# Graph convolution and routed experts on one core: four operand buffers, f16 row transposes, part of the shared tiles in split f16, and second results through a table by token

### What does this kernel compute?

```python
# x: (8, 1024, 128), adj: (1024, 1024)
x = x + gnn(layernorm(x), adj, ...)      # adjacency product, 128->256, batchnorm, relu, 256->128, batchnorm
y = layernorm(x)
shared = gelu(y @ W1s + b1s) @ W2s + b2s                 # 128 -> 512 -> 128
rw = softmax(y @ Wr)                                     # 8 experts
topw, topi = top_k(rw, 2); topw = topw / sum(topw)
mask = sum(one_hot(topi, 8) * topw[..., None], axis=-2)
h = gelu(einsum('bsd,edf->bsef', y, W1p) + b1p)
priv = einsum('bsef,efd->bsed', h, W2p) + b2p
out = x + shared + einsum('bsed,bse->bsd', priv, mask)
```

### What was edited?

- The routed tiles' split operands get four buffers (`hb_hi`, `hb_lo`), and their PSUM banks four (banks 4 to 7). `cut_high` waits for the product of tile g - 4, the product for the result of g - 4.
- The rows that are scattered are already split into f16 high and low parts; these are now transposed (eight f16 transposes for a tile of 512 rows, in place of four in f32), and one ScalarE copy takes both. VectorE makes the low parts of both halves; GpSimd made those of the first half.
- Shared tiles 0 to 5 keep the f32 second product (`whole_down`) and are laid between the routing steps, from the first tile of the first half on. Tiles 6 to 15 use three f16 products (`parted_down`): GELU is computed twice, to f32 and to f16, and VectorE subtracts.
- The second results go with plain scatters to a new table `ys` by token. The early stores of `xres` are gone. At the end 16 tiles of `ys` are loaded, added to `xres` on VectorE and stored.

```diff
+        hb_hi = [fh[:, 2048 * u:2048 * u + 1024] for u in range(RING4)]
+        hb_lo = [fh[:, 2048 * u + 1024:2048 * u + 2048] for u in range(RING4)]
+        ys = nc.dram_tensor("rows_by_token", (TOK, D), f32, kind="Internal").ap()
...
             for u in range(RING8):
                 sp.wait_ge(added[u], 16 * RB * len(range(u, TILES, RING8)))
+            for t in range(NT):
+                if t >= RING8:
+                    sp.wait_ge(combined, t - RING8 + 1)
+                sp.dma_start(yload[t % RING8].rearrange("p (b d) -> p b d", b=BT),
+                             ys[t * T:(t + 1) * T, :].rearrange("(b p) d -> p b d", p=P)).then_inc(y_loaded[t % RING8], 16)
...
             def add_up(i):
                 u = i % RING8
-                pool.wait_ge(y_out, TILES + i + 1 + RING)
+                pool.wait_ge(y_out, TILES + i + 1 + RING4)
                 for j in range(RB):
                     row = y_rows[u][:, j * AW:(j + 1) * AW]
-                    pool.indirect_dma_start(out, bass.IndirectOffsetOnAxis(row[:, WHO - D:WHO - D + 1].bitcast(i32), 0),
-                                            row[:, TAIL:AW], None, compute_op=ALU.add).then_inc(added[u], 16)
+                    pool.indirect_dma_start(ys, bass.IndirectOffsetOnAxis(row[:, WHO - D:WHO - D + 1].bitcast(i32), 0),
+                                            row[:, TAIL:AW], None,
+                                            bounds_check=TOK - 1, oob_is_err=False).then_inc(added[u], 16)
...
-            pool.wait_ge(stored, 16 * NT)
...
+            def gelus_parted(u, t):
+                act.wait_ge(down_done, t + 1)
+                for c in range(FC):
+                    act.wait_ge(up_done, FC * t + c + 1)
+                    act.wait_ge(lo_done, FC * (t - WHOLE) + c + 1)
+                    for o in (h32, h_hi[u]):
+                        ins = nc.scalar.activation(o[:, c * T:(c + 1) * T], bank[c][:, :], ACT.Gelu,
+                                                   bias=vec[:, VEC["b1s"][0] + c:VEC["b1s"][0] + c + 1], scale=1.0 / WSCALE)
+                    ins.then_inc(gelu_done, 1)
...
+            for t in range(NT):
+                act.wait_ge(combined, t + 1)
+                act.dma_start(out[t * T:(t + 1) * T, :].rearrange("(b p) d -> p b d", p=P),
+                              xres[:, t * T:(t + 1) * T].rearrange("p (b d) -> p b d", b=BT)).then_inc(stored, 16)
...
-            def cut_high(g, u, n):
+            def cut_high(g, r, n):
                 w = slice(2 * n * TR, (2 * n + 2) * TR)
                 if n == 0:
-                    v.wait_ge(down_done, NT + g + 1)
+                    v.wait_ge(down_done, NT + g - 1)
                 v.wait_ge(gelu_done, NSH + FC * (g + 1) + 2 * n + 2)
-                nc.vector.tensor_copy(h_hi[u][:, w], h32[:, 2 * T * u + w.start:2 * T * u + w.stop]).then_inc(hi_r, 1)
+                nc.vector.tensor_copy(hb_hi[r % RING4][:, w], h32[:, 2 * T * (r % 2) + w.start:2 * T * (r % 2) + w.stop]).then_inc(hi_r, 1)
...
+            for t in range(NT):
+                tile = xres[:, t * T:(t + 1) * T]
+                v.wait_ge(y_loaded[t % RING8], 16 * (t // RING8 + 1))
+                tt(tile, tile, yload[t % RING8], ALU.add).then_inc(combined, 1)
...
+            def rows_t(t):
+                pe.wait_ge(pay_l, t + 1)
+                if t >= 2:
+                    pe.wait_ge(xt_out, t - 1)
+                o = bank[5 + t % 2][:, :].bitcast(f16)
                 for j in range(BT):
-                    ins = transpose(b_[:, j * P:(j + 1) * P], scratch[t % 2][:, j * P:(j + 1) * P], ident[:, :])
+                    for k, part in enumerate(pay_parts(t)):
+                        ins = transpose(o[:, k * T + j * P:k * T + (j + 1) * P], part[:, j, :], ident16)
                 ins.then_inc(row_t, 1)
...
+            def parted_down(u, t):
+                pe.wait_ge(lo_done, FC * (t - WHOLE + 2))
+                pe.wait_ge(ffn_out, t + 1)
                 for j in range(BT):
                     mm(bank[4 + u][:, j * D:(j + 1) * D], ones16[:, :], b2s_full, start=True, stop=False)
                     for c in range(FC):
-                        ins = mm(bank[4 + u][:, j * D:(j + 1) * D], h_all[u][:, c * T + j * P:c * T + (j + 1) * P],
-                                 w2s[:, c * D:(c + 1) * D], start=False, stop=c == FC - 1)
+                        l = tuple(h[:, c * T + j * P:c * T + (j + 1) * P] for h in (h_hi[u], h_lo[u]))
+                        a, b_ = SW + W2S + c * D, SW + W2L + c * D
+                        ins = three_pass(bank[4 + u][:, j * D:(j + 1) * D], l, (wall[:, a:a + D], wall[:, b_:b_ + D]),
+                                         False, c == FC - 1)
                 ins.then_inc(down_done, 1)
...
+            for t in range(HT):
+                rows_t(t)
+                if t >= 1:
+                    logits(t - 1)
+                if t in (2, 3):
+                    shared_up(0, (2 * t - 4, 2 * t - 3))
+                if t >= 4:
+                    whole_down(0, (t - 4,))
+            logits(HT - 1)
+            shared_up(1)
+            whole_down(1, (0, 1))
+            ranks(0)
+            whole_down(1, (2, 3))
+            shared_up(2)
+            whole_down(2)
             pe.wait_ge(ranks_out, 1)
+            for t in range(HT, NT):
...
+            pe.wait_ge(ffn_out, WHOLE + RING)
+            parted_down(0, WHOLE)
+            with pe.Fori(WHOLE // 2, NT // 2 - 1) as i:
                 for u in range(2):
                     shared_up(2 * i + u + 2)
-                    shared_down(1 - u, 2 * i + u + 1)
+                    parted_down(1 - u, 2 * i + u + 1)
```

More of the change, by code:

```diff
@@ L44 @@
 RING8 = 8
+WHOLE = 6
 RCAP = TOK + TR
@@ L117, in build @@
         wall = r1h[:, 0:(E + 1) * 2048]
-        w2s = region1[:, E * 1024 + 512:(E + 1) * 1024]
+        w2s = region1[:, 15616:16128]
+        ident16 = region1[:, 16128:16192].bitcast(f16)
         pay0 = region1[:, 9216:9216 + HB * AW]
@@ L156, in build @@
         pay = [pay0, pay1]
+        yload = [region1[:, 9216 + u * T:9216 + (u + 1) * T] for u in range(RING8)]
         payh = [p_.bitcast(f16) for p_ in pay]
@@ L247, in build @@
         y_done, y_t, x2_done = sem("y_done"), sem("y_t"), sem("x2_done")
-        row_done, row_t, xt_h, xt_l, lg_done, lg_out = (
-            sem(n) for n in ("row_done", "row_t", "xt_h", "xt_l", "lg_done", "lg_out"))
+        row_done, row_t, xt_out, lg_done, lg_out = (
+            sem(n) for n in ("row_done", "row_t", "xt_out", "lg_done", "lg_out"))
         exp_in, exp_done = sem("exp_in"), sem("exp_done")
@@ L255, in build @@
         pay_h, tables = sem("pay_h"), sem("tables")
-        pay_l = [sem(f"pay_l{s}") for s in range(HALVES)]
+        pay_l = sem("pay_l")
         up_done, gelu_done, lo_done, down_done, ffn_out = (
@@ L262, in build @@
         added = [sem(f"added{u}") for u in range(RING8)]
-        stored = sem("stored")
+        y_loaded = [sem(f"y_loaded{u}") for u in range(RING8)]
+        combined, stored = sem("combined"), sem("stored")
         RING = 2
@@ L272, in build, with pay_parts @@
         NSH = NT * FC
+        LSH = (NT - WHOLE) * FC
         def four(ap):
             return ap.rearrange("p (j n) -> p j n", j=BT)
-        def pay_parts(s, tl):
-            v = payh[s].rearrange("p (b n) -> p b n", n=2 * AW)[:, tl * BT:(tl + 1) * BT, :]
+        def pay_parts(t):
+            v = payh[t // HT].rearrange("p (b n) -> p b n", n=2 * AW)[:, t % HT * BT:(t % HT + 1) * BT, :]
             return v[:, :, 0:D], v[:, :, D:2 * D]
[L282 to L286, removed]
         @block.sync
@@ L404, in load_second @@
                              rows_of(xs2, g, slice(D, BW)).rearrange("(j p) n -> p j n", p=P)).then_inc(rows_loaded[r], 16)
-            for t in range(HT):
-                store(t)
             sp.wait_ge(tables, 1)
@@ L425, in _ @@
                 load_first(i)
-            for t in range(NT - 2, NT):
-                store(t)
             for i in range(RING4, TILES):
@@ L525, in _ @@
             for p_ in pay:
-                pool.memset(p_.rearrange("p (b n) -> p b n", n=AW)[:, :, D + 4:AW], 0.0)
-            for tl in range(HT):
-                pay_low(pool.tensor_tensor, pool, 0, tl)
+                ins = pool.memset(p_.rearrange("p (b n) -> p b n", n=AW)[:, :, D + 4:AW], 0.0)
+            ins.then_inc(pool_made, 1)
             def dispatch(s, n):
@@ L652, in _, with pay_high, turned @@
                                          bias=bnc[:, HG:HG + 1], scale=bna[:, HG:HG + 1]).then_inc(y_done, 1)
-            def rows_high(b_, t):
+            def pay_high(t):
+                act.wait_ge(row_done, t + 1)
+                nc.scalar.activation(pay_parts(t)[0], four(scratch[t % 2]), ACT.Copy).then_inc(pay_h, 1)
+            def turned(t):
                 wait_alone(act, row_t, t + 1, act_tick)
[L657 to L662, removed]
+                both = r2h.rearrange("p (s n) -> p s n", s=2)[:, :, t * T:(t + 1) * T]
```

(156 more changed lines are left out.)

92 lines of the change are left out of this document (41 added, 51 removed).

### Where does the old version spend its time?

The page is one execution under the profiler, slowest core; times in us unless marked ns, Lnnn a source line. Parts: engine busy times, 40 slices in busy tenths (PEclk is TensorE's granted clock), DMA queues, the critical chain, the costliest instruction groups (busy, mean ns, idle before and its releaser), DMA issues.

```text
span 742.9 us, 16853 instructions
## 1 busy us (share of the span) xinstructions
PE 562.2 (76%) x4737; PEld 397.9 (54%) x4738; DVE 466.3 (63%) x1068; ACT 314.7 (42%) x654; POOL 388.9 (52%) x309
## 2 busy tenths in 40 slices
PE   5768869993657335877999998989938777777771
PEld 3423324441224222755777887878836665666661
DVE  4977987746979787445810366676625656665660
ACT  4521134325956223344444366666624333343320
POOL 4325994003742431770474056666651867677775
PEclk9979879997995557999999999999977999999995
DMA  7911154106000000221184566566414666665643
GB/s 275 315 48 58 65 161 161 50 0 254 0 0 0 2 0 9 71 82 33 50 255 106 124 165 156 148 166 154 133 53 100 102 91 92 94 96 87 97 48 28
DMA packets 120568, 72.98 MB, mean 98 GB/s; under 512 B 53406, under 2 KB 112976, under 8 KB 120530
## 3 DMA queue, kind: packets, MB, share of 16 engines
q1 hardware_dynamic: 103506, 54.32, 27.8%
q0 software_dynamic: 17024, 18.24, 12.8%
HBM read 28.99 MB, written 35.20 MB: 86 GB/s over the span
## 4 chain that ended last, share of the span: by engine, by line
PE 39%; issue 20%; DVE 14%; POOL 6%; ACT 3%; DMA 1%; DVEq 0%; ACTq 0%; POOLq 0%; SPq 0%
PE bank L1226 10%; PE bank L1225 9%; PE bank L1368 9%; PE bank L1227 8%; DVE misc L1190 2%; DVE region L1176 2%; DVE region L975 2%; POOL misc L517 2%; PE bank L1412 2%; DVE st L939 2%; POOL result L549 1%; DVE xres L934 1%; ACT region L709 1%; POOL rstd L465 1%; PE bank L1323 1%
## 5 line engine op out<-in xcount | busy, mean ns | idle before, releaser
L1225 PE MATMUL bank<-region 128*128 (+2 forms) x1128 | 282.5, 268 | 43.6 <-issue 14.6
L1226 PE MATMUL bank<-region 128*128 (+2 forms) x1128 | 285.0, 267 | 0.0
L1227 PE MATMUL bank<-region 128*128 (+2 forms) x1128 | 283.0, 265 | 0.0
L709 ACT ACTIVATE region<-bank,vec 128x256 f32<-128x256 f32 x312 | 127.2, 480 | 160.9 <-PE bank L1227 156.3
L549 POOL DMA_INDIRECT result<-misc x78 | 123.0, 1577 | 62.3 <-DVE misc L1190 48.6
L1225 PEld LDWEIGHTS bank<-region 128*128 128x128 f16 (+1 forms) x1128 | 111.4, 99 | 79.9 <-issue 51.1
L1226 PEld LDWEIGHTS bank<-region 128*128 128x128 f16 (+1 forms) x1128 | 111.6, 99 | 32.1 <-issue 3.8
L1176 DVE CAST region<-region 128x512 f16<-128x512 f32 x156 | 66.9, 429 | 98.3 <-PE bank L1227 76.1
L1227 PEld LDWEIGHTS bank<-region 128*128 128x128 f16 (+1 forms) x1128 | 112.2, 99 | 29.1 <-issue 3.7
L1181 DVE TENSOR_TENSOR region<-region 128x512 f16<-128x512 f32 x156 | 108.3, 694 | 17.2 <-DVE region L1176 1.4
L540 POOL DMA_INDIRECT second_rows<-misc x78 | 80.4, 1031 | 70.9 <-ACT misc L719 50.8
(11 more groups left out here) (199 smaller groups left out, 783.4 us busy)
## 6 DMA issues: line engine op xcount, KB each, us to landing
misc<-first_rows SPq DMA_DIRECT2D x39, 136.0 KB, 2.3
misc<-second_rows SPq DMA_DIRECT2D x39, 136.0 KB, 2.4
weights_cut<-wprep SPq DMA_DIRECT2D x9, 512.0 KB, 3.0
region<-in_adj SPq DMA_DIRECT2D x8, 512.0 KB, 7.8
xres<-in_x SPq DMA_DIRECT2D x8, 512.0 KB, 7.6
region<-weights_cut SPq DMA_DIRECT2D x1, 4096.0 KB, 14.2
result<-xres SPq DMA_DIRECT2D x16, 256.0 KB, 2.6
second_rows<-trash SPq DMA_DIRECT2D x15, 264.0 KB
```

The costliest lines, as they stand in the source:

```text
L709: nc.scalar.activation(h32[:, 2 * T * u + c * TR:2 * T * u + (c + 1) * TR], bank[2 * u + pair][:, c % 2 * TR:(c % 2 + 1) * TR], ACT.Gelu, ...
L1225: mm(o, lh, rh, start=start, stop=False)
L1226: mm(o, lh, rl, start=False, stop=False)
L1227: return mm(o, ll, rh, start=False, stop=stop)
```

### How fast was the old version?

| what | value |
|---|---|
| time, median of three | 744.98 us |
| profiled execution: time, span | 744.82 us, 742.9 us |
| busy share of the span: PE, DVE, ACT, POOL | 76%, 63%, 42%, 52% |
| granted clock of TensorE over the span | 0.904 |
| granted clock from 225 to 240 us, and 250 to 280 us | 0.61, and 0.50 |
| routing of the first half begins, `L975` | 247.4 us |
| shared tiles end | 418.7 us |
| first routed pass ends (`L709` of its last tile) | about 542 us |
| second routed pass: first operand landed, last sum taken | 560.5 us, 722.3 us |
| last plain row of the chain, GpSimd | 735.6 us |
| cast, subtraction, weighted sum on DVE (`L1176`, `L1181`, `L1190`), mean | 0.43, 0.69, 0.34 us |
| PE from 620 to 700 us | 62.5 of 80 us busy, clock 1.00 |

### What was predicted before the run?

The prediction took a loop of waits, not an engine, to limit the second routed pass, with VectorE's work the next limit. Its terms summed as 745 - 41 - 5 - 22 + 16 = 693 us, range 676 to 714.

### What happened to the run time?

The edit saved 6.8% of the run time.

The kernel takes 694.87 us (median; 694.39 to 696.12) where the kernel before took 745.64 us beside it: a ratio of 0.9321, with a 95% interval of 0.9304 to 0.9339, so 6.8% faster. 693 us were predicted, with a range of 676 to 714.

A forecast was written before the change was run, and what follows sets the result against it.

The forecast's parts named there:

- The loop of waits: Second routed pass: four buffers remove both waits, a tile falls from 4.19 to 3.15 us, 41 us less over 39 tiles.
- Plain scatters stay below the new limit: Second routed pass: GpSimd's two scatters drop from 1.58 to about 1.03 us each and stay below VectorE's work.
- The first pass: First routed pass, 3.2 us a tile with PE nearly full: the buffers give about 5 us.
- The shared tiles' split f16 product: Shared tiles: split f16 products take 2.9 instead of 4.0 us, so ten tiles save about 10 us.
- Shared tiles in TensorE's idle time: Routing: six shared tiles fill TensorE's idle time, about 12 us less.
- The last stage: End of kernel: 4 MB read and 4 MB written, about 37 us behind the last sum instead of 21, 16 more.
- The slower course that was named: Passes keep their periods, shared tiles stay at 6.6 us, last stage 28 us longer: about 760 us; chance of slower 0.04.

### Why the total came out right, with most of its terms off

The main cause of the gain is that four PSUM banks, with four operand buffers beside them, opened a closed loop of waits in the second routed pass. That pass fell from 171.7 to 130.5 us. With both waits put back to two tiles and all else kept, it took 169.0 us and the kernel 730.8 us in place of 694.9. The second gain is 30.1 us in the routing and shared stage. At least 13.5 us of it come from laying shared tiles between the routing steps. Against them stand 21.8 us more behind the last sum.

- **The loop of waits, forecast as 41 us less: right in mechanism, and in size with some luck.** The prediction read that the cast waits for a product and the next product for the sum that follows on VectorE. That was so: a tile took 4.19 us before, and 4.2 us again when both waits were put back, with plain scatters. The measured gain is 41.2 us. Three details were off. Both waits need not fall: with the bank's wait opened alone the kernel took 695.2 us, the whole gain, and with the operand's opened alone 703.9 us, with the pass 8 us longer than in the kernel after. VectorE was named as the next limit, with 2.9 us of work a tile, and 3.15 us a tile were taken. In the trace the chain is TensorE's, 12.8 us for four tiles, which is 3.2 us each, with a pause of 1.1 us in each four; VectorE was busy 106.5 of 130.5 us. And the pass was taken as 162 us long, from its second tile to a sum on the chain of waits, where it was 171.7. The step from 4.19 to 3.2 us makes 38.6 us for 39 tiles; the other 2.6 us came at the pass's ends, which the forecast left out.
- **Plain scatters stay below the new limit: right.** They took 1.12 us, not 1.03, against 1.58 for the adding ones before. With four buffers and adding scatters each took 1.65 us with 0.30 us between, GpSimd became the limit, the pass took 146.8 us and the kernel 700.6 us. So plain scatters with the loop closed gave 2.7 us of the pass (171.7 to 169.0), the opened loop with adding scatters 24.9 us, and both together 41.2 us. The opened loop needs the cheaper scatter, too.
- **The first pass, forecast as 5 us less: missed.** It fell by 0.4 us (136.0 to 135.6), and with both waits put back it took 135.2 us. There was no loop of waits to open. TensorE was busy 113.5 of the 124 us from 418 to 542 us already before, and the pause of about 1 us in each four tiles is there in both kernels.
- **The shared tiles' split f16 product, forecast as 10 us less: wrong.** The price of a tile was right (6.6 to 5.5 us), the gain is nothing. With the f32 product kept for all tiles the kernel took 693.0 us against 694.9. The split tiles need four subtractions from VectorE, which is making the routing tables and cutting the experts' bias just then. TensorE waits 6.33 us for them, and then runs at 1.2 GHz until 352 us (granted clock 0.51 from 345 us). That the engine that makes the operand was busy with something else was not looked at. Making the tables at another time was not tried.
- **Shared tiles in TensorE's idle time, forecast as 12 us less: right in kind, too small.** The stage fell by 30.1 us, and the kernel with f32 products throughout ended this stage at the same time. So all of it comes from what is left: the order, and the cheaper transposes. With f32 products throughout TensorE was busy 126.9 of 143.0 us, against 134.4 of 173.4 us before: 7.5 us less busy time and 22.9 us less idle time. With three tiles taken out of the first half's routing alone, 13.5 us of the stage were lost. The filled time pays twice: what is idle is used, and the granted clock, 0.50 from 250 to 280 us before, reaches 0.86 in the window from 257 us and 1.00 from 267 us. The Trainium skill says this of the engine, in "TensorE: Matmul & The Clock Gate", Part 1: the throttled state is the default, and activity releases it. The trace agrees: with the tiles out, the granted clock was 0.50 in both of these windows.
- **The last stage, forecast as 37 us behind the last sum in place of 21: the 37 right, the 21 wrong.** Measured were 36.6 and 14.8. The 21 us came from a last sum at 722.3 us on the chain of waits, while sums of later tiles ran beside that chain until 728.1. The term was 21.8 us, not 16.

Two terms were too favourable, the first pass by 4.6 us and the last stage by 5.8. The shared stage was 8.1 us better than forecast, with 10 us of it not come and 18 us more than expected from the rest. These errors nearly cancel, which is why the total is within 2 us. That is luck: the sum was better than its parts.

The slower course that was named had the passes at their old periods, the shared tiles at 6.6 us and the last stage 28 us longer. By the forecast's own terms that makes 777 us (693 + 41 + 5 + 10 + 28) and not the 760 given. Of its parts only the first pass kept its period, and that without a new loop of waits.

The last stage, seen closely: the last sum ends at 656.4 us, the last scatter is issued at 662.4, the first load at 664.7, and after that 8.4 MB move in 28 us. From the timeline:

```profile
662.43 0.98 POOL L546 DMA_INDIRECT rows_by_token<-misc  x1 [0.31 <-issue]
664.71 16.51 SPq L432 DMA_DIRECT2D region<-rows_by_token  x16
...
688.41 0.69 DVE L1243 TENSOR_TENSOR xres<-xres,region 128x512 f32<-128x512 f32 x1 [0.81 <-DMA region<-rows_by_token]
```

The busy share of the DMA engines in tenths and the traffic, from 655 to 693 us in 40 equal slices:

```profile
DMA  0000000000039789999999999999999999999930
GB/s 1 1 1 0 1 1 1 0 1 1 0 91 337 230 244 294 309 338 346 345 347 343 348 346 346 344 346 345 346 345 347 344 347 343 347 345 334 324 106 6
```

In the middle of it the traffic holds at 343 to 348 GB/s, reads and writes together, with the DMA engines at least 90% busy. The Trainium skill, in "DMA: Bandwidth & Descriptors", section "Where 436 GB/s comes from", gives about 358 GB/s as one core's half of what the memory of two cores can do. The trace lies 3 to 4% below that, but only one core runs here, and no run shows that this limit and not another held the traffic. At 346 GB/s the 8.4 MB alone would take 24.3 us of the 28 us, an estimate from this trace. Keeping these bytes off entirely, by adding in memory, was tried and costs 6 us more.

What stays open: how much of the 30 us each part of the new order and the cheaper transposes gives, beyond the 13.5 us of the first half's three tiles. The cause of the pause of 1.1 us in each four routed tiles stays open, too. It stands where TensorE's loop begins anew, but the loop of two shared tiles has no such pause (busy 26.8 of 27 us from 358 to 385 us); the loop of the routed tiles also fetches the numbers of the experts. Neither a longer loop nor one without that was tried.

### What carries over to other kernels?

When an engine near its limit shows small gaps each tile, follow the waits once around: two buffer waits can close a loop through other engines. Try opening each alone: here the bank's wait was enough, and the other brought nothing beside it. A cheaper product on one engine can be worth nothing where its operand comes from an engine that is busy with something else at that time; lay such tiles where the supplier is free, or keep the dearer form there. And when a stage's bounds are read, take the first and the last event of the engine, not those on the chain of waits. Last, look at each term of a sum that came out right: here four errors of 5 to 18 us hid in a total within 2.

### What did the runs show of the hardware?

- Adding scatters of 128 rows of 512 B took GpSimd 1.58 us each with two buffers and 1.65 us in the faster pass, plain ones of the same rows 1.12 us. In the faster pass 0.30 us lay between two adding ones.
- Behind 6.33 us of idle time TensorE ran at its lower level: the granted clock was 1.00 from 338 to 345 us and 0.51 from 345 to 352. The idle time ended at 346 us.
- In the routed passes TensorE stood still for about 1.1 us in each 12.8 us, where its loop of four tiles begins anew. In the loop of two shared tiles it did not.
